# A two-layer adaLN network on one core: the chunked linear-attention layer and the last linear layer as one phase with one list of slots

## The chip, the core and the metric

The kernel runs on one core of a Trainium2 chip. The metric is the device time of one launch in microseconds (us). Before the change it is 2140.87 us, the median of three runs (2138.34 to 2157.05).

The names of the engines: PE multiplies matrices (PEld is its weight load, which overlaps), DVE, ACT and POOL work on vectors, and SP issues the DMAs. Each engine runs its own list of instructions in order and meets the others at semaphores.

## The reference

Sixteen batch elements of 512 rows and 256 columns pass through two layers. Each layer has two halves, and each half is `x = x + gate * f(layernorm(x) * (1 + c) + s)`, with gate, c and s computed per element from a small input.

```python
x = x + ga * _L0_attn_ref(h, ...)      # causal softmax attention, 16 heads of 16
x = x + gb * _L0_ffn_ref(h, ...)       # 256 -> 1024 -> 256 with GELU, composed weights
x = x + ga * _L1_attn_ref(h, w_attn, w_proj)
x = x + gb * _L1_ffn_ref(h, W, b, lora_down, lora_up, down_aux, up_aux)
```

The change touches the last two. The third is causal linear attention: q and k pass elu + 1, and row t gets `sum_{u<=t} (q_t.k_u) v_u / (sum_{u<=t} q_t.k_u + 1e-6)`, which is then multiplied by w_proj. The fourth is one linear layer of 256 x 256 with a bias; its weight is W plus a product of four small matrices.

## The kernel before, in words

The program is a row of phases with a barrier of all engines between them: setup, softmax attention, weight composition, feed-forward, **chunked_phase** (L756, the third half-layer; tiles named lin_...) and **linear_phase** (L1616, the fourth; tiles named out_...). Between two phases x goes through HBM.

Products with weights run in fp32r as three passes over a value split in a high and a low part: hi x hi, hi x lo, lo x hi. So each activation is split by an engine before PE can use it.

In chunked_phase one body of the loop is one batch element b. PE follows a table, PLAN, of 28 entries (slot, name, part, offset, bank). Their names: hT transposes the normalised rows; qk (4 parts) and v (2) are the projections; kn transposes k; scores (4 parts) are the products inside chunks of 128 rows; kv sums up k and v over earlier chunks; values with `before` adds the chunk's own part and that of the earlier chunks; nrm (4) transposes the result so that it can be divided by its denominator; aT transposes the divided rows, and o (2) is the output projection. An offset of -1 or 1 means that the entry works on the element before or after b. Eight PSUM banks are in use: four for scores (st), one for values (pv), and three (gen0 to gen2) that all other entries share in turn. `bank_free` makes PE wait until the last reader of a bank is done.

The other engines' work hangs on the same table: `due` gives for each of 30 slots what an entry of PLAN asks of ACT, DVE or POOL some slots later. Within one slot the order is that of PLAN. So an engine's order in a body is fixed, and an instruction whose input is late holds up all behind it. The DVE steps that matter here: copy (L983, masks two of the four score tiles), feat (L1006 and L1015, elu + 1 from ACT's exp L928), sums (L994, after kv), nrm (L1024 to L1032, three operations), aT (L1037, the low parts, after ACT's high parts L959), o (L1045, times the gate). POOL masks the other two score tiles (L894) and adds x (L883).

`bodies` (L81) writes the bodies for b = -1, 0, 1, then a hardware loop that holds two elements per iteration (six iterations, b = 2 to 13), then b = 14, 15, 16.

linear_phase is a loop of the same form with a much shorter body: ACT normalises (L210) and modulates (L223, L229), PE transposes (L216), adds the bias by a matmul (L1775) and does 24 matmuls of 256 columns (L1781), DVE takes statistics (L180), makes the low part (L236), multiplies by the gate (L130) and adds x for one half of the rows, POOL for the other (L137). Ahead of it stand the loads of the weights and the chain that composes them (L1751 to L1756 and L1713 to L1728).

## Time and profile before

| | us |
|---|---|
| median of the runs | 2140.87 |
| profiled execution, own time | 2140.97 |
| its span | 2139.2 |

| stretch of the span | what runs | us |
|---|---|---|
| 1448 to 1469 | first body (b = -1) of chunked_phase | 21 |
| 1469.36 to 1967.63 | bodies 0 to 14 | 498.3 |
| 1967.63 to 2010.93 | body 15 and the end of chunked_phase | 43.3 |
| 2010.93 to 2040 | barrier, loads, weights and first element of linear_phase | 29 |
| 2040 to 2139.2 | its 16 elements | 99 |

A row of the timeline is one instruction or a merged run of equal ones: start, duration, engine, line, what is written and read, and, in brackets, how long the engine sat idle before it and what released it. "issue" stands for idle time in which the engine waited for no semaphore that the profile shows.

### The profile page before, as it was taken

The page shows a single profiled execution, that of the slowest core. Times are in us where ns is not written, and L with a number is a line of the kernel's source. Part 1 is how long each engine was busy: PE and PEld are TensorE (multiplying, and loading weights), DVE is VectorE, ACT ScalarE, POOL GpSimd, SP SyncE. Part 2 cuts the span into 40 slices and gives each one's busy share as a digit, 9 for nine tenths or more (in the row PEclk, how much of TensorE's full clock was granted, in tenths as well). Part 3 has the DMA queues.
Part 4 walks back from the last instruction along what each step waited for, and adds up shares of the span by engine and source line. Part 5 has one row for each costly group of instructions (what it writes and reads, how often), then busy time and mean ns, then how long its engine had stood idle before and what let it go on. Part 6 is the DMA issues. An engine that isn't in the chain of part 4 may idle for free. (4 is left out here: it accounts for less than half of the span.)

```text
span 2139.2 us, 50641 instructions
## 1 busy us (share of the span) xinstructions
PE 1894.1 (89%) x16538; PEld 1535.1 (72%) x16538; DVE 1436.8 (67%) x4213; ACT 1065.1 (50%) x2001; POOL 513.4 (24%) x787
## 2 busy tenths in 40 slices
PE   5799999999999999859699999997989898999477
PEld 3566767676667676547699999985878777778366
DVE  5578778787777787535466666664757665666388
ACT  1466666566656665524333333324545444555176
POOL 3323222222323222300011121112222222222233
PEclk8799999999999999979899999998999999999699
DMA  3544444444444444159611111001121111211333
GB/s 104 90 85 96 94 93 101 86 98 92 94 92 93 93 85 87 44 133 201 171 60 49 39 39 59 29 21 53 34 66 44 55 47 53 66 34 46 135 122 138
DMA packets 81180, 172.31 MB, mean 81 GB/s; under 512 B 19341, under 2 KB 31078, under 8 KB 80742
## 3 DMA queue, kind: packets, MB, share of 16 engines
q1 hardware_dynamic: 78950, 169.41, 31.9%
q8 instruction: 108, 1.77, 0.3%
q10 hardware_dynamic: 2048, 0.53, 0.1%
q14 instruction: 74, 0.61, 0.1%
HBM read 85.39 MB, written 33.62 MB: 56 GB/s over the span
## 5 line engine op out<-in xcount | busy, mean ns | idle before, releaser
L569 DVE CUSTOM_DVE_ANT_0 soft_nat<-soft_nat,soft_neg_mask 128x512 f32<-128x512 f32 (+3 forms) x1024 | 479.2, 517 | 144.2 <-PE soft_nat L642 130.1
L496 ACT ACTIVATE soft_pT<-soft_st 128x512 f32<-128x512 f32 x640 | 375.0, 598 | 321.6 <-PE soft_st L657 319.6
L474 POOL TENSOR_SCALAR_AFFINE_SELECT soft_pT<-soft_pT 128x256 f32<-128x256 f32 (+1 forms) x384 | 177.0, 482 | 612.7 <-ACT soft_pT L496 573.6
L657 PE MATMUL soft_st<-soft_pack 97*128 97x512 f32 (+3 forms) x1024 | 291.3, 346 | 26.7 <-DMA soft_pack<-soft_mrow 24.6
L642 PE MATMUL soft_nat<-soft_pack 96*128 96x512 f32 (+3 forms) x1024 | 283.4, 339 | 15.0 <-DVE soft_mcol L569 7.8
L642 PEld LDWEIGHTS soft_nat<-soft_pack 96*128 96x128 f32 x1024 | 176.4, 194 | 61.2 <-issue 27.1
L657 PEld LDWEIGHTS soft_st<-soft_pack 97*128 97x128 f32 x1024 | 166.8, 192 | 50.8 <-DMA soft_pack<-soft_mrow 44.5
L1535 ACT ACTIVATE ffn_g<-ffn_up 128x512 f32<-128x512 f32 x128 | 76.5, 598 | 221.8 <-PE ffn_up L1582 221.2
L671 PE MATMUL soft_pv<-soft_pT,soft_vaug 128*32 128x512 f32 (+3 forms) x2048 | 168.0, 446 | 1.5 <-ACT soft_oT L511 1.5
L894 POOL TENSOR_SCALAR_AFFINE_SELECT lin_pT<-lin_pT 128x512 f32<-128x512 f32 x128 | 78.6, 635 | 327.3 <-ACT lin_pT L916 327.1
L569 DVE DVE_READ_ACCUMULATOR2_ANT soft_mcol<- 128x1 f32 x1024 | 146.0, 143 | 0.0
L1595 PE MATMUL ffn_down<-ffn_w_hi,ffn_g_lo 128*128 128x256 f32 x512 | 144.9, 283 | 0.0
L1595 PE MATMUL ffn_down<-ffn_w_lo,ffn_g_hi 128*128 128x256 f32 x512 | 144.8, 283 | 0.0
L1595 PE MATMUL ffn_down<-ffn_w_hi,ffn_g_hi 128*128 128x256 f32 x512 | 144.3, 282 | 0.0
L983 DVE TENSOR_TENSOR lin_pT<-lin_st,lin_tri 128x512 f32<-128x512 f32 x128 | 82.4, 685 | 75.7 <-PE lin_st L1061 75.0
L671 PEld LDWEIGHTS soft_pv<-soft_pT,soft_vaug 128*32 128x32 f32 x2048 | 54.4, 110 | 103.5 <-issue 99.6
L1559 DVE CAST ffn_g_hi<-ffn_g 128x512 fp32r<-128x512 f32 x128 | 58.3, 456 | 103.6 <-ACT ffn_g L1535 103.6
L196 POOL TENSOR_TENSOR ffn_ln_rstd<-ffn_ln_veps,top_minus_half 128x4 f32<-128x4 f32 x16 | 18.5, 1157 | 377.2 <-DVE ffn_ln_veps L192 377.2
L1561 DVE TENSOR_TENSOR ffn_g_lo<-ffn_g,ffn_g_hi 128x512 fp32r<-128x512 f32 x128 | 103.3, 807 | 4.4
L1595 PEld LDWEIGHTS ffn_down<-ffn_w_hi,ffn_g_hi 128*128 128x128 f32 x512 | 97.6, 191 | 5.3
L1595 PEld LDWEIGHTS ffn_down<-ffn_w_lo,ffn_g_hi 128*128 128x128 f32 x512 | 97.6, 191 | 5.0
L1595 PEld LDWEIGHTS ffn_down<-ffn_w_hi,ffn_g_lo 128*128 128x128 f32 x512 | 97.6, 191 | 0.0
(239 smaller groups left out, 4326.3 us busy)
## 6 DMA issues: line engine op xcount, KB each, us to landing
soft_pack<-soft_split SPq DMA_DIRECT2D x768, 64.0 KB, 2.4
soft_ln_x<-in_x SPq DMA_DIRECT2D x16, 512.0 KB, 3.6
soft_xres<-in_x SPq DMA_DIRECT2D x16, 512.0 KB, 3.9
x_after<-soft_xres SPq DMA_DIRECT2D x16, 512.0 KB, 2.7
comp_raw<-in_b SPq DMA_DIRECT2D x32, 256.0 KB, 5.1
comp_raw<-in_a SPq DMA_DIRECT2D x32, 256.0 KB, 4.7
ffn_x<-x_after SPq DMA_DIRECT2D x16, 512.0 KB, 4.1
x_after<-ffn_x SPq DMA_DIRECT2D x16, 512.0 KB, 2.8
```

The costliest lines, as they stand in the source:

```text
L474: e.affine_select(out=part, in_=part, pattern=[[0, part.shape[1]], [1, P]], compare_op=ALU.is_ge, fill=0.0, base=0, channel_multiplier=-1) ...
L496: e.activation(dst, bank[:], ACT.Exp, scale=float(HD) ** -0.5).then_inc(s[f"exp{i}_done"], 1)
L569: mm = e.tensor_tensor_reduce(bank[:, at:at + keys], bank[:, at:at + keys], neg_mask[:, S - keys:S], 1.0, LOWEST, ALU.add, ALU.max, cols[: ...
L642: mm = e.matmul(bank[:, at:at + keys], pack[0:MAX_ROW, 0, hd, P * t:P * t + P], pack[0:MAX_ROW, 1, hd, 0:keys], start=(i == 0), stop=True, ...
L657: mm = e.matmul(bank[:, at:at + S - P * t], pack[0:rows, 1, hd, P * t:P * t + P], pack[0:rows, 0, hd, P * t:S], start=True, stop=True, ski ...
L671: mm = e.matmul(pv[32 * hd:32 * hd + 32, P * j:S], vaug[par][:, j, 4 * G + hd, :], pT[G % 2][:, sl, at:at + S - P * j], start=(j == 0), st ...
L894: e.affine_select(out=rows, in_=rows, pattern=[[0, T], [1, P]], compare_op=ALU.is_ge, fill=0.0, base=0, channel_multiplier=-1).then_inc(s[ ...
L983: e.tensor_tensor(pT[part % 2][:, i, :].rearrange("p (t x) -> p t x", t=T), st[i][:].rearrange("p (t x) -> p t x", t=T), tri[:].rearrange( ...
L1535: e.activation(g32[:, j % 2, :], up[j % 2][:], ACT.Gelu_apprx_tanh).then_inc(s["gelu_done"], 1)
L1559: e.tensor_copy(g[0][:, j % RING, :], g32[:, j % 2, :]).then_inc(s["g_hi_done"], 1)
L1561: e.tensor_tensor(g[1][:, j % RING, :], g32[:, j % 2, :], g[0][:, j % RING, :].bitcast(F32), ALU.subtract).then_inc(s["g_lo_done"], 1)
L1595: mm = e.matmul(bank[:, t % 2 * D:(t % 2 + 1) * D], g[z][:, j % RING, t * P:(t + 1) * P], w2[a][:, j, :], start=(i == 0 and j == 0 and t % ...
```

## The change

chunked_phase becomes tail_phase and takes the whole of linear_phase in. PLAN has 32 entries: the new ones are hT2 (two parts; transposes the normalised rows of the last half-layer) and out (two parts; bias and 24 matmuls), both with offset -2, so that body b finishes element b - 2. They share the three gen banks. The x between the two half-layers stays in SBUF (x2): POOL adds it (add), DVE takes its statistics, and POOL also does the last addition (add2). The old entries stand in another order and on other banks: qk 1 moves from slot 18 to 24, v and kn of the next element to the end, kv 0 from the end of a body to slot 2 of the next, kv 1 from slot 14 to 18. vaug has one buffer and not two. The weights are composed in the first body, with PE's small matmuls between its projections, and the first scores wait for them. `elements` writes bodies -1 to 3, a loop of five iterations with two elements each (b = 4 to 13), and bodies 14 to 17.

```diff
+def elements(e, n, body, first, last):
+
+
+
+    for b in range(-1, first):
+        body(b)
+    with e.Fori(0, (last - first) // 2) as i:
+        body(i * 2 + first)
+        body(i * 2 + (first + 1))
+    for b in range(last, n + 2):
+        body(b)
...
-    vaug = [m.sb(f"vaug{i}", [P, T, C, 2, 4, 32]) for i in range(2)]
+    vaug = m.sb("vaug", [P, T, C, 2, 4, 32])
...
-    PLAN = [(0, "scores", 0, 0, None), (1, "qk", 2, 0, 0), (2, "nrm", 3, -1, 1), (3, "qk", 3, 0, 2), (4, "values", 0, 0, None),
-            (6, "aT", 0, -1, 0), (6, "aT", 1, -1, 1), (7, "scores", 1, 0, None), (8, "kn", 1, 0, 2), (9, "nrm", 0, 0, 0),
-            (9, "o", 0, -1, 1), (10, "hT", 0, 1, 2), (11, "hT", 1, 1, 0), (12, "o", 1, -1, 1), (13, "values", 1, 0, None),
-            (14, "kv", 1, 0, 2), (15, "scores", 2, 0, None), (16, "nrm", 1, 0, 0), (17, "qk", 0, 1, 1), (18, "qk", 1, 1, 2),
-            (20, "values", 2, 0, None), (22, "v", 0, 1, 0), (23, "scores", 3, 0, None), (24, "nrm", 2, 0, 1),
-            (25, "kn", 0, 1, 2), (25, "v", 1, 1, 0), (27, "values", 3, 0, None), (28, "kv", 0, 1, 1)]
-    STATISTICS = (6, 8, 10, 12)
...
+    PLAN = [(0, "scores", 0, 0, None), (1, "nrm", 3, -1, 0), (1, "qk", 2, 0, 1), (2, "kv", 0, 0, 2), (3, "hT2", 0, -2, 0),
+            (4, "values", 0, 0, None), (5, "hT2", 1, -2, 1), (5, "qk", 3, 0, 2), (6, "aT", 0, -1, 0), (6, "aT", 1, -1, 1),
+            (7, "scores", 1, 0, None), (8, "nrm", 0, 0, 2), (9, "o", 0, -1, 0), (10, "hT", 0, 1, 1), (11, "hT", 1, 1, 2),
+            (11, "out", 0, -2, 0), (12, "out", 1, -2, 1), (13, "values", 1, 0, None), (14, "o", 1, -1, 2),
+            (15, "scores", 2, 0, None), (16, "kn", 1, 0, 0), (16, "nrm", 1, 0, 1), (17, "qk", 0, 1, 2), (18, "kv", 1, 0, 0),
+            (20, "values", 2, 0, None), (23, "scores", 3, 0, None), (24, "nrm", 2, 0, 1), (24, "qk", 1, 1, 2),
+            (25, "v", 0, 1, 0), (27, "values", 3, 0, None), (28, "v", 1, 1, 1), (29, "kn", 0, 1, 2)]
+    STATISTICS = (0, 4, 5, 6)
+    STATISTICS2 = (18, 18, 20, 20)
...
+    DVE_STEPS = {"scores": (("copy", 1),), "kv": (("sums", 1),), "hT": (("hT", 2),), "hT2": (("lo2", 3),), "nrm": (("nrm", 1),),
+                 "aT": (("aT", 2),), "o": (("o", 2),), "out": (("out", 2),), "qk": (("feat", 2),)}
...
+    FIRST = 4
...
+                e.wait_ge(s["y_done"], 2 * (b + 1))
+                e.dma_start(x_out[b], gated2[:]).then_inc(s["stored"], 16)
...
+                since(e, s["y_done"], 2 * (b - 1) + i + 1)
+                e.tensor_tensor(x2[:, rows, :], xres[:, rows, :], gated[:, rows, :], ALU.add).then_inc(s["x_done"], 1)
+
+            def add2(b, i):
+                rows = slice(2 * i, 2 * i + 2)
+                e.wait_ge(s["gated2_done"], 2 * b + i + 1)
+                e.tensor_tensor(gated2[:, rows, :], gated2[:, rows, :], x2[:, rows, :], ALU.add).then_inc(s["y_done"], 1)
...
-                    if slot_ == 16 and valid(b + 2, n):
+                    if slot_ == 11 and valid(b + 2, n):
                         norm.rsqrt(e, b + 2)
+                    if slot_ == 22 and valid(b - 1, n):
+                        norm2.rsqrt(e, b - 1)
...
-                    if slot_ in (13, 16) and valid(b - 1, n):
-                        i = (slot_ - 13) // 3
+                    if slot_ in (14, 16) and valid(b - 2, n):
+                        add2(b - 2, (slot_ - 14) // 2)
+                    if slot_ in (15, 18) and valid(b - 1, n):
...
-                    if slot_ in (20, 21, 22, 23) and valid(b + 2, n):
-                        norm.normalise(e, b + 2, slot_ - 20)
+                    if slot_ in (13, 14, 15, 16) and valid(b + 2, n):
+                        norm.normalise(e, b + 2, slot_ - 13)
+                    if slot_ in (23, 24, 25, 26) and valid(b - 1, n):
+                        norm2.normalise(e, b - 1, slot_ - 23)
...
+                        if step == "hT2":
+
+                            since(e, s["out_ready"], 2 * bb)
+                            norm2.modulate(e, bb, part, bank)
+                            norm2.modulate_hi(e, bb, part, bank, 0)
...
-                                since(e, s["pv_ready"], 4 * (bb - 1))
+                                since(e, s["pv_ready"], 4 * bb)
...
-                        if slot_ == 14:
+                        if slot_ == 10:
                             norm.variance(e, b + 2)
+                    if valid(b - 1, n):
+                        for t in range(T):
+                            if slot_ == STATISTICS2[t]:
+                                e.wait_ge(s["x_done"], 2 * (b - 1) + t // 2 + 1)
+                                norm2.statistics(e, b - 1, t)
+                        if slot_ == 21:
+                            norm2.variance(e, b - 1)
...
+                        if step == "lo2":
+                            norm2.lo(e, bb, part, 0)
+                        if step == "out":
...
+                            e.tensor_tensor(gated2[:, 2 * part:2 * part + 2, :], bank[:].rearrange("p (t d) -> p t d", t=2),
+                                            gate2[:, ds(bb, 1), :].to_broadcast([P, 2, D]), ALU.mult).then_inc(s["gated2_done"], 1)
...
+                if what == "hT2":
+                    norm2.transpose(e, bb, part, bank)
+                if what == "out":
+                    if part == 0:
...
+                    e.matmul(bank[:], pick[:], bias_rows[:].rearrange("p r d -> p (r d)"), start=True, stop=False,
+                             skip_group_check=True)
+                    for t in (2 * part, 2 * part + 1):
+                        for a, z in PASSES:
+                            for kc in range(C):
+                                mm = e.matmul(bank[:, t % 2 * D:(t % 2 + 1) * D], h2[z][:, kc, t * P:(t + 1) * P], w[a][:, kc, :],
+                                              start=False, stop=(a, z, kc) == (*PASSES[-1], C - 1), skip_group_check=True)
+                    mm.then_inc(s["out_ready"], 1)
...
+                if (what, part) == ("qk", 1):
+                    e.wait_ge(s["small_loaded"], 112)
+                    e.matmul(st[0][0:rank, 0:D], ldt[:], da[:], start=True, stop=True).then_inc(s["t1_ready"], 1)
...
-                if waiting is not None:
-                    before(b, waiting)
-
-            bodies(e, n, body)
+                    if isinstance(b, int) and b == -1:
+                        compose(what, part)
+
...
-def linear_phase(nc, m, n, x_in, x_out, w_t, bias, low_rank, gates, consts, mods):
...
-            chunked_phase(nc, m, n, mid[1], mid[2], weights, norm, gates[2], consts)
-        with Memory(nc, "out") as m:
-            linear_phase(nc, m, n, mid[2], out, a["w_lin"], a["bias"],
-                         (a["lora_down_t"], a["down_aux"], a["lora_up_t"], a["up_aux_t"]), gates[3], consts, pair(1, 1))
+            tail_phase(nc, m, n, mid[1], out, weights, norm, gates[2], consts, a["w_lin"], a["bias"],
+                       (a["lora_down_t"], a["down_aux"], a["lora_up_t"], a["up_aux_t"]), gates[3], pair(1, 1))
```

Here is how it moves the rows of DVE. First the stretch of a body of the loop from the low parts of aT (lin_aT_lo) to the product with the gate (lin_gated) that frees the bank of o. Before:

```order
L1015 SCALAR_TENSOR_TENSOR lin_kT<-lin_gen,lin_low 128x512
L177 ISA
L50 ISA
L180 BN_STATS lin_ln_stats<-lin_ln_x 128x6 x2
L1036 REGISTER_ALU
L1037 TENSOR_TENSOR lin_aT_lo<-lin_gen,lin_aT_hi 128x512 x2
L983 TENSOR_TENSOR lin_pT<-lin_st,lin_tri 128x512 x2
L180 BN_STATS lin_ln_stats<-lin_ln_x 128x6
```

And now (written-out body; names lose their numbers, so lin_ln_h_lo is here the low part of the new normalisation):

```order
L1136 SCALAR_TENSOR_TENSOR lin_kT<-lin_gen,lin_low 128x512
L250 TENSOR_TENSOR lin_ln_h_lo<-lin_ln_h,lin_ln_h_hi 128x512
L1158 TENSOR_TENSOR lin_aT_lo<-lin_gen,lin_aT_hi 128x512 x2
L1093 TENSOR_TENSOR lin_pT<-lin_st,lin_tri 128x512 x2
L1145 TENSOR_SCALAR lin_den<-lin_gen 128x16
L1147 RECIPROCAL lin_rec<-lin_den 128x16
L1153 TENSOR_TENSOR lin_on<-lin_gen,lin_rec 128x4x4x16
L203 BN_AGGR lin_ln_mv<-lin_ln_stats 128x2 x4
L205 TENSOR_SCALAR lin_ln_minus_mean<-lin_ln_mv 128x4
L206 TENSOR_SCALAR lin_ln_veps<-lin_ln_mv 128x4
L1166 TENSOR_TENSOR lin_gated<-lin_gen,lin_gate 128x512
```

The new low part stands ahead of lin_aT_lo, and the six operations of the variance ahead of lin_gated.

Second, DVE around the sums of the earlier chunks (lin_sums), for the second pair of score parts. Before:

```order
L1045 TENSOR_TENSOR lin_gated<-lin_gen,lin_gate 128x512
L988 REGISTER_ALU
L994 TENSOR_TENSOR lin_sums<-lin_gen,lin_own 128x768
L983 TENSOR_TENSOR lin_pT<-lin_st,lin_tri 128x512 x2
L1024 TENSOR_SCALAR lin_den<-lin_gen 128x16
L1026 RECIPROCAL lin_rec<-lin_den 128x16
L1032 TENSOR_TENSOR lin_on<-lin_gen,lin_rec 128x4x4x16
```

Now:

```order
L1093 TENSOR_TENSOR lin_pT<-lin_st,lin_tri 128x512 x2
L1145 TENSOR_SCALAR lin_den<-lin_gen 128x16
L1147 RECIPROCAL lin_rec<-lin_den 128x16
L1153 TENSOR_TENSOR lin_on<-lin_gen,lin_rec 128x4x4x16
L194 BN_STATS lin_ln_stats<-lin_x 128x6 x2
L1127 TENSOR_SCALAR lin_low<-lin_ex 128x512
L1136 SCALAR_TENSOR_TENSOR lin_qT<-lin_gen,lin_low 128x512
L1104 TENSOR_TENSOR lin_sums<-lin_gen,lin_own 128x768
L194 BN_STATS lin_ln_stats<-lin_x 128x6 x2
L203 BN_AGGR lin_ln_mv<-lin_ln_stats 128x2 x4
```

The sums moved from ahead of the copy of scores 2 to behind that copy, nrm 1, two statistics and the features of the projection that PE does just before kv.

## Rows read from the trace of the kernel before

**Rows 1.** Windows of core 0: start:end, length, busy us (count) per engine, PE clock, DMA share, GB/s.
```profile
1683.40:1714.50 31.10, 30.25 (x440) 25.75 (x439) 21.66 (x49) 17.55 (x32) 8.62 (x12) 1.00 0.18 57
...
2040.00:2134.00 94.00, 73.75 (x530) 66.84 (x529) 85.66 (x206) 68.72 (x116) 37.61 (x44) 0.97 0.39 140
```
**Rows 2.** Timeline of POOL: the same operation in three bodies one after another.
```profile
1683.41 1.02 POOL L196 TENSOR_TENSOR lin_ln_rstd<-lin_ln_veps,top_minus_half 128x4 f32<-128x4 f32 x1 [2.72 <-DVE lin_ln_veps L192]
...
1714.53 1.02 POOL L196 TENSOR_TENSOR lin_ln_rstd<-lin_ln_veps,top_minus_half 128x4 f32<-128x4 f32 x1 [2.72 <-DVE lin_ln_veps L192]
...
1752.06 1.02 POOL L196 TENSOR_TENSOR lin_ln_rstd<-lin_ln_veps,top_minus_half 128x4 f32<-128x4 f32 x1 [2.72 <-DVE lin_ln_veps L192]
```
**Rows 3.** Timeline of PE at a loop edge of chunked_phase.
```profile
1592.11 1.17 PE L1061 MATMUL lin_st<-lin_qT,lin_km 32*128 32x128 f32 x32 [2.37 <-issue]
...
1596.06 1.21 PE L1117 MATMUL lin_gen<-lin_ln_h_hi,lin_w_hi 128*128 128x512 f32 x2 [2.79 <-issue]
```
**Rows 4.** Timeline of POOL in linear_phase: three elements.
```profile
2102.06 1.02 POOL L196 TENSOR_TENSOR out_ln_rstd<-out_ln_veps,top_minus_half 128x4 f32<-128x4 f32 x1 [3.70 <-DVE out_ln_veps L192]
...
2108.60 1.02 POOL L196 TENSOR_TENSOR out_ln_rstd<-out_ln_veps,top_minus_half 128x4 f32<-128x4 f32 x1 [3.70 <-DVE out_ln_veps L192]
...
2114.90 1.02 POOL L196 TENSOR_TENSOR out_ln_rstd<-out_ln_veps,top_minus_half 128x4 f32<-128x4 f32 x1 [3.70 <-DVE out_ln_veps L192]
```
**Rows 5.** Timeline of PE in linear_phase: both bias matmuls of an element, and eight transposes.
```profile
2050.84 0.48 PE L1775 MATMUL out_out<-out_bias_rows,out_pick 128*128 128x512 f32 x1
...
2052.59 0.40 PE L1775 MATMUL out_out<-out_bias_rows,out_pick 128*128 128x512 f32 x1
...
2105.79 1.09 PE L216 MATMUL out_hT<-top_ident,out_ln_n 128*128 128x128 f32 x8 [0.65 <-ACT out_ln_n L210]
```
**Rows 6.** Timeline of a straight body of chunked_phase, from aT to o.
```profile
1634.72 1.04 PE L1139 MATMUL lin_gen<-top_ident,lin_on 128*128 128x128 f32 x8
...
1637.26 1.29 DVE L1037 TENSOR_TENSOR lin_aT_lo<-lin_gen,lin_aT_hi 128x512 fp32r<-128x512 f32 x2 [1.54 <-ACT lin_aT_hi L959]
1637.59 1.09 ACT L916 ACTIVATE lin_pT<-lin_st 128x512 f32<-128x512 f32 x2
...
1638.00 0.66 PE L1104 MATMUL lin_gen<-top_ident,lin_oT 128*128 128x128 f32 x4 [0.66 <-DVE lin_aT_lo L1037]
1638.36 1.23 POOL L894 TENSOR_SCALAR_AFFINE_SELECT lin_pT<-lin_pT 128x512 f32<-128x512 f32 x2 [6.67 <-ACT lin_pT L916]
1638.46 1.28 DVE L983 TENSOR_TENSOR lin_pT<-lin_st,lin_tri 128x512 f32<-128x512 f32 x2
...
1639.99 0.16 DVE L1024 TENSOR_SCALAR lin_den<-lin_gen 128x16 f32<-128x16 f32 x1
...
1640.47 0.42 DVE L1032 TENSOR_TENSOR lin_on<-lin_gen,lin_rec 128x256 f32<-128x256 f32 x1
```
**Rows 7.** Timeline of the same body: sums, exp and features.
```profile
1627.66 0.96 DVE L994 TENSOR_TENSOR lin_sums<-lin_gen,lin_own 128x768 f32<-128x768 f32 x1 [1.89 <-PE lin_gen L1072]
...
1631.21 0.60 ACT L928 ACTIVATE lin_ex<-lin_gen 128x512 f32<-128x512 f32 x1 [0.43 <-PE lin_gen L1117]
1631.84 0.43 DVE L1006 TENSOR_SCALAR lin_low<-lin_ex 128x512 f32<-128x512 f32 x1 [0.84 <-ACT lin_ex L928]
1632.38 0.69 DVE L1015 SCALAR_TENSOR_TENSOR lin_qT<-lin_gen,lin_low 128x512 f32<-128x512 f32 x1
```
**Rows 8.** Groups by line from 1350 us on: busy us, mean ns of one, idle before.
```profile
L210 ACT ACTIVATE lin_ln_n<-lin_ln_x,lin_ln_nmr,lin_ln_rstd 128x256 f32<-128x256 f32 x64 | 34.6, 591 | 0.0
...
L236 DVE TENSOR_TENSOR out_ln_h_lo<-out_ln_h,out_ln_h_hi 128x512 fp32r<-128x512 f32 x32 | 21.8, 713 | 3.6 <-ACT out_ln_h_hi L229 3.6
```
**Rows 9.** Timeline: first scores of bodies 0 and 15 on PE, and chunked_phase's last store.
```profile
1469.36 1.17 PE L1061 MATMUL lin_st<-lin_qT,lin_km 32*128 32x128 f32 x32
...
1967.63 1.17 PE L1061 MATMUL lin_st<-lin_qT,lin_km 32*128 32x128 f32 x32
...
2010.93 0.34 SPq L844 DMA_DIRECT2D x_after<-lin_xres  x1
```

More of the change, by code:

```diff
@@ L175, in statistics @@
         if t == 0:
-            if not self.stream:
+            if self.loads:
                 e.wait_ge(self.s["x_loaded"], 16 * (b + 1))
@@ L752, in _, with tail_phase @@
             bodies(e, n, body)
-def chunked_phase(nc, m, n, x_in, x_out, weights, norm, gates, consts):
+def tail_phase(nc, m, n, x_in, x_out, weights, norm, gates, consts, w_t, bias, low_rank, gates2, mods2):
     k = consts
@@ L856, in body @@
                     e.dma_start(gate[:], gates[ds(b - 1, 1), :].to_broadcast([P, D])).then_inc(s["gate_loaded"], 16)
-            bodies(e, n, body)
-            store(n - 1)
+                if isinstance(b, int) and b == 1:
+                    e.dma_start(gate2[:], gates2.rearrange("(o b) d -> o b d", o=1).to_broadcast([P, n, D])).then_inc(
+                        s["gate2_loaded"], 16)
+                if valid(b - 2, n):
+                    store(b - 2)
+            elements(e, n, body, FIRST, n - 2)
             e.wait_ge(s["stored"], 16 * n)
@@ L959, in body @@
                             e.activation(aT[0][:, part, :], bank[:], ACT.Copy).then_inc(s["aT_hi_done"], 1)
-            bodies(e, n, body)
+            elements(e, n, body, FIRST, n - 2)
         @block.vector
@@ L1048, in body @@
                                             ALU.mult).then_inc(s["gated_done"], 1)
-            bodies(e, n, body)
+            elements(e, n, body, FIRST, n - 2)
         @block.tensor
@@ L1075, in states, with values @@
                 mm.then_inc(s["kv_ready"], 1)
-            def values(b, g, par):
+            def values(b, g):
                 c, ev = g // 2, g % 2
@@ L1152, in shared, with compose, body @@
                     mm.then_inc(s["o_ready"], 1)
-            def body(b, par, half_b):
-                waiting = None
+            def compose(what, part):
+                if (what, part) == ("qk", 1):
+                    e.wait_ge(s["small_loaded"], 112)
+                    e.matmul(st[0][0:rank, 0:D], ldt[:], da[:], start=True, stop=True).then_inc(s["t1_ready"], 1)
+                if (what, part) == ("v", 0):
+                    e.wait_ge(s["t1_done"], 1)
+                    e.matmul(st[0][0:ud, 0:D], lut[:], t1[:], start=True, stop=True).then_inc(s["t2_ready"], 1)
+                if (what, part) == ("v", 1):
+                    e.wait_ge(s["t2_done"], 1)
+                    for c in range(C):
+                        mm = e.matmul(st[1][:, c * D:(c + 1) * D], t2[:, c * P:(c + 1) * P], uat[:], start=True, stop=True)
+                    mm.then_inc(s["w_ready"], 1)
+            def body(b):
                 for j, (at, what, part, off, bank) in enumerate(PLAN):
-                    if what != "kv" and waiting is not None:
-                        before(b, waiting)
-                        waiting = None
                     if not valid(b + off, n):
@@ L1164, in body @@
                     if what == "scores":
+                        if isinstance(b, int) and (b, part) == (0, 0):
+                            e.wait_ge(s["whole_done"], 1)
                         scores(b, part)
                     elif what == "values":
-                        values(b, part, par)
-                        waiting = part
+                        values(b, part)
+                        before(b, part)
                     elif what == "kv":
-                        states(b + off, part, par if off == 0 else 1 - par, gen[bank])
+                        states(b + off, part, gen[bank])
                     else:
                         shared(what, part, b + off, gen[bank])
-                if waiting is not None:
-                    before(b, waiting)
-            bodies(e, n, body)
+                    if isinstance(b, int) and b == -1:
+                        compose(what, part)
+            elements(e, n, body, FIRST, n - 2)
 def setup_phase(nc, m, n, c_in, wmod_in, logits_in, consts, mods, gates, picked, weights, norm):
```

290 lines of the change are left out of this document (103 added, 187 removed).

## Prediction, written before the result was known

> **What bounds the kernel now.** I read the windows first. In a straight body of chunked_phase (one without a loop edge) PE is busy 30.25 of 31.1 us at a granted clock of 1.00, DVE 21.7, ACT 17.6 [rows 1]: PE is the bound, with little air. In linear_phase PE is busy 73.75 of 94 us and DVE 85.7, so there DVE is nearly the bound and PE idles between elements [rows 1]. The timeline then gives the periods. One operation of POOL recurs after 31.12 us, then after 37.53 us [rows 2]; the second interval crosses the end of a loop iteration. PE shows why: before the first two groups of the new iteration it sits idle for 2.37 and 2.79 us with "issue" as the reason, and the group behind them takes 1.21 us [rows 3]. An edge of the large loop so costs 6.4 us in this pair. In linear_phase the same comparison gives 6.54 and 6.30 us, an edge of 0.24 us and about 6.4 us per element [rows 4].
>
> The stalls of a straight body are few. From the start of aT to the start of nrm 0 lie 3.28 us, of which 0.66 us is a wait for DVE's low part, and o starts 0.69 us after nrm [rows 6]; all in all I count about 1.4 us per body.
>
> **The change part by part.** First the PE work that comes into a body. The two halves of out start 1.75 us apart (2052.59 less 2050.84), so both are 3.5 us; the eight transposes are 1.09 us with the last one's tail, about 0.9 us from start to start [rows 5]. That is 4.4 us per element, on an engine that has less than 1 us free: on the path in full. What it replaces is 6.4 us per element [rows 4]. If nothing else happened a body would be 31.1 + 4.4 = 35.5 us.
>
> Second, the waits. I walked one straight body with the durations of the rows and the new order of each engine. A reader starts about 0.2 us after PE's group ends, other hops are 0.03 to 0.1 us (ACT's exp ends at 1631.81, DVE starts at 1631.84 [rows 7]). Groups of PE not in the rows are sized from start to start in the same body: qk 1.5, kv 0.8, values 1.0, `before` 0.8, scores 1.1, nrm 0.4, o 1.6, v 1.6 (estimates from that body of 31.1 us).
> (a) `before` 0 needs the sums of kv 0, and DVE makes them behind the features of qk 2. From the end of qk 2: 0.2 + exp 0.60 + low 0.43 + feature 0.69 + sums 0.96, with hops 3.1 us [rows 7]. PE has kv, one transpose group and values to do meanwhile, 0.8 + 0.45 + 1.0. Stall 0.8 us; before, kv stood far ahead.
> (b) o 0 needs both low parts of aT. ACT is busy with the second modulation of the new normalisation when qk 3 ends, so its exp ends 1.0 us after aT starts; then low and feature 1.2 [rows 7], the new low part 0.71 [rows 8], aT's low parts 1.29 [rows 6]: 4.3 us. PE has aT 1.0, scores 1.1 and nrm 0.4. Stall 1.8 us with a short one ahead of nrm, against 1.1 before.
> (c) out 0 uses the bank of o 0, which DVE frees by the product with the gate. Behind the low parts stand the copy of scores (1.28), nrm's three operations (0.90, from 1639.99 to 1640.89) [rows 6], six small operations of the variance (0.65) and the product (0.7). That is 3.5 us against o and two transposes, 2.5 us. Stall 1.0 us, against 0.3 before.
> (d) `before` 2 is like (a), with two statistics and no transposes in between: 3.2 less 0.8 and 1.0, stall 1.4 us, none before.
> (e) values 3 wait for POOL's mask of scores 3, which follows ACT's copy, and that is now queued behind two rows of the new normalisation. These wait for POOL's rstd (1.02 [rows 2]) after DVE's variance. A mask is done 2.0 us after its copy starts (1637.59 to 1639.59) [rows 6]. Stall 0.45 us.
> Sum 5.5 us against 1.4: 4.0 more. So **a straight body is 39.5 us**, 8.4 more than now.
>
> Each stall can be smaller, to nothing if its late engine is in truth early, and the sum can't be below PE's work, so a body lies between 35.5 and, with each hop 0.1 us longer in every chain, about 41. I take 39.5, as the walk closes on itself: with the buffers and queues as it leaves them the next body starts the same.
>
> What I cost at nothing: ACT gets 4 x 0.59 of normalisation [rows 8] and four modulations, DVE statistics and gate, POOL two more adds; their sums stay at two thirds of a body or less. SP's loads and stores lie 10 us or more ahead of their readers; x no longer passes through HBM between the halves. The single vaug buffer makes v's copy wait for `before` 3, which puts km 0.8 us behind it; scores 0 start 1.9 us behind it (v and kn of PE cover that, and if v were gone the next scores would wait about 1.5 us).
>
> The sum, against the profiled execution (2140.97 us; the median of the runs is 2140.87, so no correction):
> - Weights composed in body -1: three small products of PE, two copies and one addition of DVE in series ahead of the first scores. No row here is the same; 3 to 5 us from copies of 0.4 and an addition of 0.7, I take +3.7.
> - Bodies 0 and 1 have no out yet but most of the stalls: +6.5 for both.
> - Bodies 2 to 14, thirteen of them: 13 x 8.4 = +109.2.
> - The large loop has five iterations and not six, so four edges and not five: -6.4.
> - From the first scores of body 15 to the end. Before, 2139.2 - 1967.6 = 171.6 us [rows 9], with barrier, weights and sixteen elements. After: body 15 is a body without the next element's work (7.4 us less, of which about 4 come back as waits that it covered), 36 us; body 16 with nrm, aT, o and the out of element 14, partly at the low clock, 20 us; then the last element's chain in series: gate 0.7, add 1.3, statistics and variance 1.5, rstd 1.3, normalise 2.4, transposes 1.6, modulate 3.1, low 0.7, both out at the low clock 5.8, gate and add 2, store 4, 25 us. 81 us, -90.9.
> Sum +22.1: **2163 us**, 1.0% over the runs before. I call it slower, but only just: within 1% (2119 to 2162) is about what a measurement of this kernel can't tell from no change.
>
> On the loop edge a page speaks against large bodies. The rows show 6.4 us for a loop of 69 us and 0.24 for one of 13 us [rows 2 to 4]. If the cost grew with the loop's length, four edges at 6.4 x 79/69 = 7.3 would be 3.7 us more than in my sum; if a far jump costs its fetch whatever the length, the sum stands. The Trainium skill, page "Runtime: NRT & Kernel Launch", section "Instruction fetch mechanics", says the latter: a taken branch to a target outside the two pages held makes the engine wait for a fetch of the target. The trace agrees with its short and its long loop; which holds for a longer one no run here shows.
>
> **The rivals.**
> *Not slower: the stalls are not there.* If DVE and ACT run ahead of PE as in the body now, where the longest stall is 0.66 us [rows 6], a body is 35.5 us. Then 13 x 4.4 = 57, first bodies +2, weights +3.7, edge -6.4, end -96: 2101 us. For it speaks that DVE would be busy only about 27 of 35.5 us; against it, that all five waits come from an instruction put into an ordered queue ahead of one that PE needs at once. It decides at a body of 37.8 us (31.1 + (109.2 - 22.1)/13), stalls of 3.7 us in all: below that the change gains.
> *Much slower: the clock falls in each body.* Stalls (b) and (c) lie 3 us apart, 2.8 us idle in 5.5. At a loop edge 5.2 us idle in 7 brought the half clock for a few groups, and of the edge's 6.4 us some 1.2 us is slowness and not idleness [rows 2, 3]; 1.5 us per body is 20 us, 2183. Against it: linear_phase has PE idle a fifth of the time and still 0.97 [rows 1].
> *It does not do what it says*, for example a first body that waits for the small loads: 10 us once, 2173, hardly more.
>
> **How the numbers follow.** The walk holds: 0.68, spread about evenly around 2163 by 15 us, so 0.33 within 1%, 0.34 slower, 0.01 faster. Stalls away: 0.20, faster. Clock or a longer chain: 0.10, slower. The rest 0.02, slower. So faster 0.21, same 0.33, slower 0.46. The range reaches from 2115 (a body of 35.8, nearly all stalls away) to 2188 (a body of 41.4, above the upper bound of the walk); below it lies the greater part of the first rival, some 0.15, and above it 0.04. The likeliest case alone would be 2143 to 2185.
>
> **What would show it.** The time between the first scores of two bodies without an edge: 39.5 us, or 35.5 for the first rival. PE idle ahead of `before` 0 and 2 with lin_sums as releaser, ahead of o 0 with lin_aT_lo, ahead of out 0 with lin_gated, ahead of values 3 with lin_pT of POOL. A granted clock of 1.00 in a straight body; 0.9 would be the second rival. Four large-loop edges of 6 to 7 us. From the first scores of body 15 to the end 81 us. Wrong would make it above all a queue of DVE or ACT that is less full than walked, as 1 us per body is 13 us of the time.

## The result

Over twenty runs each, before takes 2142.78 us and the changed kernel 2128.89 us: ratio 0.9941, 95% interval 0.9924 to 0.9957. That is 0.6% faster, inside the range and inside the 1% called no change, but on the other side of before than the forecast (2163 us). The profiled execution of after has a span of 2119.7 us against 2139.2; its time of 2121.4 us is the shortest of the twenty, so the two traces lie 19.5 us apart where the medians lie 13.9.

Windows of after: a straight body, the second body of an iteration with the loop edge at its end, the body behind the edge, and the time from the first scores of body 15 on (columns as in [rows 1]).

```profile
1607.00:1645.60 38.60, 34.39 (x472) 29.29 (x468) 25.45 (x62) 21.99 (x40) 12.91 (x16) 1.00 0.15 46
1645.60:1686.30 40.70, 34.84 (x474) 29.55 (x472) 25.51 (x62) 23.98 (x44) 12.89 (x16) 1.00 0.13 44
1686.30:1725.20 38.90, 34.68 (x472) 29.56 (x472) 25.47 (x62) 20.81 (x37) 12.91 (x16) 1.00 0.13 46
2039.70:2119.70 80.00, 49.69 (x531) 42.53 (x529) 30.25 (x69) 25.37 (x45) 20.00 (x22) 0.80 0.08 29
```

A straight body takes 38.6 us, PE is busy 34.4 of it, and the body with the edge is only 2 us longer, with the clock at 1.00 throughout. PE's stalls in a straight body, from its timeline:

```profile
1731.21 0.94 PE L1217 MATMUL lin_pv<-lin_qT,lin_sums 128*128 128x128 f32 x6 [0.42 <-DVE lin_sums L1104]
1737.96 0.47 PE L1286 MATMUL lin_gen<-lin_w_hi,lin_aT_hi 128*128 128x256 f32 x2 [1.23 <-DVE lin_aT_lo L1158]
1741.08 0.50 PE L1266 MATMUL lin_gen<-lin_bias_rows,lin_pick 128*128 128x512 f32 x1 [0.53 <-DVE lin_gated L1166]
1754.48 0.94 PE L1217 MATMUL lin_pv<-lin_qT,lin_sums 128*128 128x128 f32 x6 [1.40 <-DVE lin_sums L1104]
1760.35 1.08 PE L1208 MATMUL lin_pv<-lin_pT,lin_vaug 128*32 128x128 f32 x32 [0.45 <-issue]
```

These are the five places of the walk, with 4.0 us together. The last one has no releaser in its row, but POOL's mask of these scores ends at 1760.26 us, just ahead of it:

```profile
1759.03 1.23 POOL L957 TENSOR_SCALAR_AFFINE_SELECT lin_pT<-lin_pT 128x512 f32<-128x512 f32 x2 [1.78 <-ACT lin_pT L983]
```

The loop edge, which in before had two stalls and then slow groups [rows 3], has one and goes on at full clock:

```profile
1686.31 1.17 PE L1182 MATMUL lin_st<-lin_qT,lin_km 32*128 32x128 f32 x32 [1.82 <-issue]
1687.41 0.66 PE L1225 MATMUL lin_gen<-top_ident,lin_oT 128*128 128x128 f32 x4
1687.82 0.71 PE L1238 MATMUL lin_gen<-lin_ln_h_hi,lin_w_hi 128*128 128x512 f32 x2
```

First PE work of the phase, first scores of body 0 and of body 15 (the latter two answer to [rows 9]):

```profile
1444.08 1.94 PE L230 MATMUL lin_gen<-top_ident,lin_ln_n 128*128 128x128 f32 x8 [7.25 <-PEq L67]
...
1466.30 1.17 PE L1182 MATMUL lin_st<-lin_qT,lin_km 32*128 32x128 f32 x32 [0.30 <-DVE lin_whole L1061]
...
2039.75 1.17 PE L1182 MATMUL lin_st<-lin_qT,lin_km 32*128 32x128 f32 x32
```

In what follows the cost of an edge is the time between the first scores of the body ahead of it and of the second body behind it, less two straight bodies (31.08 us in before, 38.57 in after); it is read from one profiled execution of each kernel. Before: 7.7, 6.8, 6.5, 8.0, 7.3, together 36.3 us. After: 2.4, 2.3, 1.9, 2.1, together 8.7 us.

### The profile page after: what moved, and what is told of

Read it like the earlier page. It is cut to its first block and busy times, and to the rows that moved or that the text cites. A ratio compares the mean times of both kernels' runs of the same rounds, so it can differ in the third digit from the quotient of the medians.

```text
span 2119.7 us, 50121 instructions
## 1 busy us (share of the span) xinstructions
PE 1877.7 (89%) x16538; PEld 1520.3 (72%) x16538; DVE 1402.9 (66%) x4197; ACT 1066.3 (50%) x2001; POOL 538.9 (25%) x802
## 3 DMA queue, kind: packets, MB, share of 16 engines
q8 instruction: 97, 1.59, 0.3%
## 5 line engine op out<-in xcount | busy, mean ns | idle before, releaser
L656 PE MATMUL soft_nat<-soft_pack 96*128 96x512 f32 (+3 forms) x1024 | 283.2, 338 | 13.9 <-DVE soft_mcol L583 9.5
```

What stands on the lines that cost most here:

```text
L656: mm = e.matmul(bank[:, at:at + keys], pack[0:MAX_ROW, 0, hd, P * t:P * t + P], pack[0:MAX_ROW, 1, hd, 0:keys], start=(i == 0), stop=True, ...
```

## The experiments

Two theories on the edge came out of the traces. PE's code comes over DMA in packets of 16 KB (97 packets, 1.59 MB in the queue table of after: packets, MB, share of the DMA engines):

```profile
q8 instruction: 97, 1.59, 0.3%
```

The Trainium skill, page "Runtime: NRT & Kernel Launch", section "Instruction fetch mechanics", gives blocks of 16 KiB or 256 instructions, fetched in order and anew at a far jump. The packets agree in size, and in the kernels without this loop (e4 and e5 below) the trace has 257 and 256 records of PE per packet. *Traffic*: in before SP issues 1.66 MB from 7 to 1 us ahead of the first scores behind the edge, in after the same 12 to 18 us ahead, and the code packets share the DMA engines with that. *Page* (the expectations call such a block of code a page): what counts is how many instructions lie between the jump's target and the end of its block.

**e1, before with small transfers in its loop.**

```diff
-                e.dma_start(x_out[b], xres[:])
+                e.dma_start(x_out[b][0:16, 0:1, 0:16], xres[0:16, 0:1, 0:16])
```

(and so for both loads of x and the gate)

> The kernel before; inside the loop of chunked_phase the four transfers of a body (two loads of x, one store, the gate) move 16 x 16 values each instead of 1.66 MB in all, at the same places and with the same semaphores, and linear_phase reads the x from before chunked_phase, so the elements of the loop are not computed. PE's list is the same to the instruction. Theory 'traffic': an edge of the large loop cost about 7.2 us before (33.45 + 36.29 against 2 x 31.1 us) because the code that PE has to fetch at the jump shares the DMA engines with the 1.66 MB that SP issues from 7 us ahead of the edge to 1 us ahead; after the change these transfers lie 14 us from it and an edge costs 1.2 to 1.7 us. It expects the second stall (1.7 to 2.8 us) and the half clock gone, a pair of bodies with an edge of 62.2 + 1.5 to 2.5 us, and 2143 - 5 x 5.5 = about 2116 us. Theory 'layout': the edge depends on where the jump and its target stand in the code, which the change moved. It expects pairs of 69.7 us as before and 2143 us.

Measured: 2135.74 us, ratio 0.997 (0.9954 to 0.9985). The edges cost 6.2, 5.7, 6.2, 6.2, 5.8 us, together 30.1. So traffic is 1.2 us of 7.3 per edge, and neither theory as written holds: both stalls stay, and the cost is lower. Without the traffic the code packets can be seen alone. DMA throughput in 40 slices, here of 1586 to 1599 us (0.325 us each); 50 is one 16 KB packet:

```profile
GB/s 0 0 0 0 3 1 2 0 50 0 0 0 0 0 0 0 0 0 50 0 0 0 0 0 0 0 0 0 0 0 0 0 0 50 0 0 0 0 0 0
```

The same of after, 1681 to 1694 us:

```profile
GB/s 0 0 0 0 0 0 0 50 0 0 0 0 0 0 0 0 0 50 0 0 0 0 0 0 0 0 0 0 0 0 0 0 0 50 0 0 0 0 0 0
```

Both have one packet some 2.7 us ahead of the first scores (1591.54 and 1686.31) and a second one 3.1 to 3.3 us behind it, just after they began. In e1 PE stops in front of the projection and goes on 3.56 us after the first scores; in after PE has work until the packet is there. The third packet comes 5.5 and 5.7 us after the first scores, though e1 stood still 2.4 us of it; at two other edges of after it comes at 7.4 and 7.5 us. What starts it isn't shown.

**e2 and e3, after with 2 MB of loads that nobody reads, at the edge and at the boundary without a jump.**

```diff
+                if extra:                       # first (e2) or second (e3) body of an iteration
+                    e.wait_ge(s["st_ready"], b * 4)
+                    for j in range(4):
+                        e.dma_start(spare[:, j], x_in[j]).then_inc(s["spare_loaded"], 16)
```

> The changed kernel; in the first body of each loop iteration SP also loads four elements of x (2 MB) to a spare tile that nobody reads, as soon as PE has done the last scores of the body before, some 9 us ahead of the first scores, so across the loop edge. PE's list is the same. Traffic: the four edges go from about 1.5 us to 6 or 7, a second stall appears behind scores 0, +18 to +22 us: about 2149 us. Layout: the edges stay at 1.5 us, 2129 us.

> The control to the one above: the same 2 MB in the second body of each iteration, so around the boundary of two bodies that has no jump. Traffic: PE fetches ahead in a straight line there and has time, 2129 us within 3, no stall ahead of scores 0. If such loads slow a body for another reason (late x, a busy DMA for the normal loads), it is slower by the same amount as the kernel with the loads at the edge, and that would not be the edge.

Measured: e2 2132.59 us (ratio to before 0.997, 0.9944 to 0.9996), edges 5.1, 2.4, 5.0, 4.9, together 17.4; e3 2129.69 us (0.9935, 0.991 to 0.9961), edges 2.1, 2.4, 2.4, 3.5. So loads across the edge cost 2.2 us per edge and 0.4 us elsewhere; both forecasts for e2, 2149 and 2129 us, missed. The first stall grows, but no second one of 2 us appears:

```profile
1688.09 1.17 PE L1192 MATMUL lin_st<-lin_qT,lin_km 32*128 32x128 f32 x32 [3.00 <-issue]
```

At three of the four edges of e2 the first stall is 2.8 to 3.0 us, and PE runs at half clock for some 3 us behind it: of the 2.8 us by which these three are dearer than an edge of after, 1.3 are the stall and 1.5 the clock.

**e5 and e4, after and before with their last large loop written out.**

```diff
-    with e.Fori(0, (last - first) // 2) as i:
-        body(i * 2 + first)
-        body(i * 2 + (first + 1))
+    for b in range(-1, n + 2):
+        body(b)
```

> The changed kernel with all bodies of the tail phase written out, no loop: the price of four edges by itself. By the trace of after they cost 1.2 to 1.7 us each: 2129 - 6 = 2123 us. By the prediction's 6.4 us each it would be 2129 - 26 = 2103 us. If straight code of this length has fetches of its own that aren't hidden, it is 2129 or more.

> The kernel before with all bodies of chunked_phase written out, no loop there; linear_phase keeps its own. The first-scores times of before give 69.7 us for a pair with an edge against 62.2 for two straight bodies, so five edges are 36 us: 2142 - 36 = about 2106 us. The changed kernel without its loop measured 2120 us. If that holds, one phase with one list is 14 us slower than two phases once no edge is in either, and the gain of the change is wholly in its edges. The rival (the edges of before are only partly due to the loop, the rest to x passing through HBM) gives 2115 us or more.

Measured: e5 2120.14 us (0.9885, 0.9849 to 0.992), e4 2102.43 us (0.9791, 0.9759 to 0.9823). Every body then takes the same, in e4 31.08 and in e5 38.58 us:

```profile
1604.04:1635.12 31.08, 30.23 (x440) 25.75 (x439) 21.72 (x49) 17.55 (x32) 8.60 (x12) 1.00 0.19 57
```

```profile
1612.03:1650.61 38.58, 34.60 (x473) 29.56 (x473) 25.46 (x62) 22.21 (x41) 12.84 (x16) 1.00 0.13 46
```

From the first scores of body 0 to the end e4 takes 633.9 us (2115.7 less 1481.8) and e5 646.4 (2118.0 less 1471.6). Without edges the one phase loses 12 us by the traces and some 18 by the medians (four runs each, e4's from 2098 to 2118 us). The gain of the change is in its edges alone.

**e6, e7, e9, e12, e13: the same programs with PE's loop moved.**

```diff
+                if isinstance(b, int) and b == -1:
+                    for _ in range(160):        # two of these waits are one instruction
+                        e.wait_ge(s["qk_ready"], 1)
```

> The kernel before with 80 more instructions on PE ahead of the loop (waits already met, after body -1), so that the loop's first instruction stands 80 places later in the code; work, waits and transfers are the same. Theory 'page': the code comes in blocks of 16 KB (108 packets, 1.77 MB in the profile's queue table); in before the target of the jump stands some 70 instructions ahead of the end of its block, PE gets there 1.2 us after it starts again and waits 1.7 to 2.8 us for the next block, then runs at half clock. Shifted, some 240 instructions of the block are ahead: the second stall and the half clock go, an edge costs 2.5 to 3.5 us and not 7.2: about 2121 us. Rival 'length': the loop is as long as before and its edge stays at 7 us: 2142 us, plus 2 to 4 us for the added waits in both.

> The changed kernel with 50 more such instructions on PE ahead of its loop. By the page theory its loop starts some 90 instructions ahead of the end of a block, so that PE gets there 2.7 us after its start and waits only 0.37 us (seen ahead of the products of kv). Shifted, 40 are left, all of them in the first scores: a second stall of 2 to 3 us within or right after scores 0, an edge of 4.5 to 7 us in place of 2.3: +9 to +19 us, 2138 to 2148 us. Rival 'length': 2129 us, plus 1 to 3 for the added waits.

> The kernel before with 192 such instructions ahead of its loop: the end of the target's block comes some 130 instructions after the target, where the changed kernel with 50 added had no second stall. Page: a first stall of 2.0 to 2.6 us, a second of at most 1 us, no half clock, a pair of bodies of 62.2 + 3 to 4 us instead of 69.7. Rival 'length' or 'this loop always': 69.7 us. The added waits cost about 19 us once, so only the trace's edges are read.

> The changed kernel with 130 more instructions of PE (waits already met) ahead of its loop. In the trace the code comes in packets: one for the target of the jump some 2.8 us before PE goes on, the next one 3.3 to 4.1 us behind it, and a third about 1.6 us after PE has entered the second block. From the third, PE reached the end of the first block some 70 instructions after the target in before (1.2 us, second stall), some 170 in after (4.1 us, none), some 130 with 50 added (none). Theory 'page': with 130 added it is some 40, inside the first scores, so PE stops there 2 to 3 us, which no earlier run of the changed kernel has: edge 5 to 7 us, not 2.3. Rival 'the changed loop has no second stall for another reason': the edge stays at 2.3 to 4 us with one stall. The added waits cost 8 to 13 us once, ahead of the loop, so the time itself is read less than the trace.

> The changed kernel with 190 instructions added ahead of its loop. With 130 added, PE stopped 0.76 us in the middle of the six matmuls of qk 2, 88 instructions after the target, where no wait stands; so the end of the block was there, and the next block came 3.2 us after the first scores began. With 190 it is 28 instructions after the target, inside scores 0, reached after 0.5 us. Theory 'page': a stop of 2.2 to 3 us inside the first scores, with half clock behind it, and a pair of bodies of 77.2 + 5 to 7 us (82 to 84) in place of 79.5. Rival: something else in the new loop spares it, the pair stays under 81.5 us.

| | instructions added | end of block behind target | edges, us | stall ahead of first scores | second stall |
|---|---|---|---|---|---|
| before | 0 | 70 | 7.7 6.8 6.5 8.0 7.3 | 2.3 to 2.6 | 1.7 to 2.8 |
| e6 | 80 | about 246 | 5.7 6.5 5.6 0.1 5.4 | 3.6 to 4.1, none at the fourth | none |
| e12 | 192 | about 134 | 4.4 2.7 2.7 2.4 2.7 | 2.3 to 2.6 | none |
| after | 0 | about 218 | 2.4 2.3 1.9 2.1 | 1.3 to 1.8 | none |
| e7 | 50 | about 168 | 5.3 2.5 5.3 2.0 | 3.2, 1.8, 3.2, 1.4 | none |
| e9 | 130 | 88 | 3.2 3.0 4.2 3.1 | 1.5 to 2.0 | 0.8, 0.5, none, 0.7 |
| e13 | 190 | 28 | 7.7 6.3 7.4 7.2 | 1.5 to 1.9 | 2.0 to 2.6 |

The 70, 88 and 28 go by where PE stops (the trace has 67, 83 and 22 records of PE up to there, so they are good to some six); the others follow by the number added, with 256 to a block. Their times: e6 2139.62 us (0.9978, 0.9951 to 1.0006), e7 2141.2 (0.9979, 0.9953 to 1.0006), e12 2143.28 (1.0003, 0.998 to 1.0025), e9 2146.45 (1.0026, 1.0003 to 1.005), e13 2165.94 (1.0117, 1.0052 to 1.0181, two runs); they hold the added waits, 8 us for 80 and 20 for 192, so the edges are read from the traces. Three expectations were off. For e6 it was an edge of 2.5 to 3.5 us, and four of five took 5.4 to 6.5: the second stall went as forecast, but the first one grew and the half clock stayed. For e7 it was a second stall of 2 to 3 us, and there is none; its time came out in the range forecast for another reason, the longer first stall. For e9 it was a stall of 2 to 3 us, and the longest is 0.76. In the last two I had put the end of after's first block 50 instructions too early. The stop itself shows where it is, in the middle of six matmuls in a row that wait for nothing. PE in e9:

```profile
1706.75 0.40 PE L1238 MATMUL lin_gen<-lin_ln_h_hi,lin_w_lo 128*128 128x512 f32 x1
1707.91 0.50 PE L1238 MATMUL lin_gen<-lin_ln_h_hi,lin_w_lo 128*128 128x512 f32 x1 [0.76 <-issue]
```

In e12, the kernel before, the second stall of [rows 3] is gone at every edge and the half clock at four of the five:

```profile
1754.35 1.17 PE L1061 MATMUL lin_st<-lin_qT,lin_km 32*128 32x128 f32 x32 [2.55 <-issue]
1755.45 0.73 PE L1117 MATMUL lin_gen<-lin_ln_h_hi,lin_w_hi 128*128 128x512 f32 x2
```

In e13, the changed kernel, they are there: 32 score matmuls are cut in 10 and 22, 2.58 us apart, and what follows takes nearly twice its time.

```profile
1712.66 0.70 PE L1182 MATMUL lin_st<-lin_qT,lin_km 32*128 32x128 f32 x10 [1.74 <-issue]
1715.95 1.66 PE L1182 MATMUL lin_st<-lin_qT,lin_km 32*128 32x128 f32 x22 [2.58 <-issue]
1717.54 1.11 PE L1225 MATMUL lin_gen<-top_ident,lin_oT 128*128 128x128 f32 x4
```

Its throughput from 1707.5 to 1720.5 us shows the second block's packet at 1713.2, 2.7 us ahead of the restart, and a packet at 1708.2, ahead of that of the target at 1709.8:

```profile
GB/s 0 0 50 0 0 0 0 50 0 0 0 0 0 0 0 0 0 50 0 0 0 0 0 0 0 0 0 0 0 0 50 0 0 0 0 0 0 0 0 0
```

So for the second stall the page theory holds in both kernels. It does not explain the longer first stall of e6 and of half the edges of e7. PE in e6:

```profile
1605.71 1.17 PE L1061 MATMUL lin_st<-lin_qT,lin_km 32*128 32x128 f32 x32 [3.91 <-issue]
1606.81 1.09 PE L1117 MATMUL lin_gen<-lin_ln_h_hi,lin_w_hi 128*128 128x512 f32 x2
```

There two packets come within 0.1 us of each other (e6, 1601.5; 0.6 us at its last edge, up to 0.4 in e7), so the target seems to be fetched together with, or behind, the block that would have followed the jump. That is argued from the packets and not tested by itself. Nor is it tested why the first stall is 0.8 us shorter in after (1.3 to 1.8 us) than in before (2.3 to 2.6).

The second row shows what else e6 pays: 1.09 us for a pair of matmuls that takes 0.7 us elsewhere. Windows of the same edge, the clock behind POOL's entry:

```profile
1607.10:1610.30 3.20, 3.20 (x11) 2.54 (x11) 1.13 (x2) 1.51 (x3) 1.23 (x2) 0.50 0.00 0
1611.00:1620.00 9.00, 8.06 (x106) 6.45 (x105) 6.81 (x17) 4.81 (x10) 1.23 (x2) 1.00 0.01 2
```

So a single stall of 3.9 us was followed by the lower of the two clock levels (granted 0.50, 1.2 GHz), and the clock is a cost of its own. An edge of before, 7.3 us on average, is 2.4 us of first stall, 2.3 of second and 2.5 besides, nearly all of it slow work. One of after, 2.2 us, is 1.6 of stall and 0.6 besides, at full clock.

**e14, both causes in the changed kernel.** The edits of e13 and e2 together.

> The same with the 2 MB of loads that SP issues across the edge, which by themselves made a pair of bodies 1 to 2.5 us longer. Theory 'page and traffic': both add up, 77.2 + 7 to 9 us, so an edge of the changed loop costs as much as one of before (7.2) or more, of the same two stalls. If the traffic only delays what is waited for anyway, it is no longer than the run before.

Measured: 2172.33 us in two runs (1.0147, 1.0087 to 1.0206), edges 8.2, 7.6, 8.6, 8.1; e13 had 7.7, 6.3, 7.4, 7.2. Page and traffic add, and traffic is again 1 us.

```profile
1798.81 0.85 PE L1192 MATMUL lin_st<-lin_qT,lin_km 32*128 32x128 f32 x10 [2.50 <-issue]
1801.52 1.66 PE L1192 MATMUL lin_st<-lin_qT,lin_km 32*128 32x128 f32 x22 [1.86 <-issue]
```

**e15, before with 96 instructions added.**

> The kernel before with 96 instructions added ahead of its loop, so that by the places found so far the loop begins some 25 instructions after the start of a block and ends 2016 after it, within eight blocks of 256. Theory 'held': after the first iteration nothing is fetched, as in one iteration of the run with 80 added; the edges cost under 1 us each, five of them 36 us less than before, and the added waits about 10 us once: 2142 - 36 + 10 = 2116 us. Rival: the block ahead is fetched all the same and pushes out the first; edges as with 80 added, 5.6 us each: 2142 - 8 + 10 = 2144 us.

Measured: 2143.07 us (0.9985, 0.9961 to 1.0009), edges 6.4, 6.3, 5.3, 6.4, 6.3, nine packets in each iteration. The theory 'held' falls. (An iteration of before has 1819 instructions of PE in the trace and not the 1990 that I counted; either would end within eight blocks here.)

**e8, e10, e11: are the stalls of the body what the walk says?**

```diff
-                 "hT": (("hT", 2),), "hT2": (("lo2", 3),)
+                 "hT": (("hT", 2),), "hT2": (("lo2", 4),)
-                    for step, part, bb, bank in due(DVE_STEPS, b, slot_):
+                    for step, part, bb, bank in sorted(due(DVE_STEPS, b, slot_), key=lambda x: x[0] != "sums"):
```

> The changed kernel without its loop (2120 us measured), and two changes to DVE's order: within a slot the sums of kv come first, ahead of the features, and the low part of the second normalisation comes one slot later, behind the low parts of aT. By the prediction's walk this takes away the stall ahead of 'before' 2 (1.4 us measured in a body), the one ahead of 'before' 0 (0.4) and 0.7 of the 1.2 ahead of o 0: a straight body of 38.6 - 2.3 = 36.3 us, and 2120 - 14 x 2.3 = about 2088 us. If the features that now come later hold up others (km, scores, kn), the body stays above 37.5 and the time above 2105 us.

Measured: 2111.21 us (0.9834, 0.9801 to 0.9867), a body of 38.02 us. A body of 36.3 us was expected. The stalls went as expected ('before' 2 from 1.4 to 0.2, o 0 from 1.2 to 0.6), but a wait of 1.56 us ahead of values 3, where after has 0.45, took most of it back, with 0.4 us ahead of a transpose. ACT, POOL and PE in e8:

```profile
1717.92 1.09 ACT L219 ACTIVATE lin_ln_n<-lin_x,lin_ln_nmr,lin_ln_rstd 128x256 f32<-128x256 f32 x2 [2.36 <-POOL lin_ln_nmr L207]
1718.92 1.06 ACT L978 ACTIVATE lin_pT<-lin_st 128x512 f32<-128x512 f32 x2
...
1719.66 1.23 POOL L952 TENSOR_SCALAR_AFFINE_SELECT lin_pT<-lin_pT 128x512 f32<-128x512 f32 x2 [1.78 <-ACT lin_pT L978]
...
1720.99 1.08 PE L1203 MATMUL lin_pv<-lin_pT,lin_vaug 128*32 128x128 f32 x32 [1.56 <-issue]
```

ACT idles 2.36 us for POOL's result with the copy that PE needs queued behind. e10 puts that copy first.

```diff
-                    if slot_ in (23, 24, 25, 26) and valid(b - 1, n):
-                        norm2.normalise(e, b - 1, slot_ - 23)
+                    if slot_ in (25, 26, 27, 28) and valid(b - 1, n):
+                        norm2.normalise(e, b - 1, slot_ - 25)
```

> The changed kernel without its loop and with DVE's two changes (2111 us, body 38.02), and ACT's four rows of the second normalisation two slots later, so behind its copy of scores 3. In that kernel values 3 waited 1.56 us for POOL's mask: ACT's copy stood behind rows that waited for POOL's rstd until 1717.92, while PE's scores 3 were done at 1716.1. Theory 'queue': the 1.56 us go, a body of 36.5 us, 2111 - 14 x 1.5 = 2090 us. Rival: PE then waits for hT2 or v instead, as those rows are later; a body of 37.5 or more, 2104 us.

Measured: 2086.66 us (0.9744, 0.9708 to 0.978), a body of 36.6 us:

```profile
1675.90:1712.50 36.60, 34.73 (x474) 29.54 (x474) 25.01 (x62) 22.40 (x41) 12.67 (x16) 1.00 0.15 49
```

> The kernel of the run before, and the loops over elements of the softmax and the feed-forward phase written out too. The loop of the softmax phase is as long on PE as that of chunked_phase (1914 against 1990 instructions by count); if its six or so edges cost 2 to 7 us each, it gains 15 to 40 us. The loop of the feed-forward phase has 683 instructions; if its edges are as cheap as those of linear_phase (0.24 us, 196 instructions) it gives nothing. Together about 2065 us; 2090 if no edge there costs anything.

e11 sets `pairs` to 0 in `bodies`. Measured: 2073.08 us (0.9679, 0.9661 to 0.9696), 8 us above what was expected. The two other loops give 13.6 us. It is the best of all, 3.2% under before.

## Why the prediction was wrong

By the two traces, in us against before:

| term | predicted | measured |
|---|---|---|
| start of body 0 | +3.7 | -3.1 |
| bodies 0 and 1 | +6.5 | +5.3 |
| bodies 2 to 14, straight part | +109.2 | +97.5 |
| edges | -6.4 | -27.6 |
| from body 15 on | -90.9 | -91.6 |
| sum | +22.1 | -19.5 |

Of the -27.6 us the fifth edge that is no longer there is 7.3, as forecast in kind; the other 20.3 come from four edges at 2.2 us each, which the sum left at their old price.

- **The edges: the step that failed.** "An edge of the large loop so costs 6.4 us", and four of them for five, -6.4. One pair of bodies gave the price where five gave 7.3 on average, and it was carried over to a new loop as a constant; there an edge costs 2.2. PE waits for two code blocks, and the second wait is hidden if PE has enough instructions left in the first block. In before these were 70, in after some 218 (e12, e13). The half clock is a further 2 us or so of before's edge and absent in after; it often goes with the second stall, but e6 kept it without one. The loads at before's edge make up 1 us more (e1, e14).
- On the weighing of the Trainium skill's page: the sum was said to stand if a jump costs its fetch whatever the loop's length. Length indeed decides nothing here, as e13 costs 7.2 and after 2.2 with the same loop. But place in the block does, and the argument asked for length only.
- **Straight bodies: right mechanism, sizes off.** PE's work came in as said (34.4 to 34.6 against 30.23, +4.3 for 4.4). All five stalls stand where the walk put them, with 0.4, 1.2, 0.5, 1.4 and 0.45 us for 0.8, 1.8, 1.0, 1.4 and 0.45: the three early ones were too long, by 1.4 us together. Against that the stalls of a body of before were counted as 1.4 us, while its own window leaves 0.85 (31.10 less 30.25 [rows 1]). So the stalls add 3.2 us and not 4.0, a body takes 38.6 and not 39.5 us, and thirteen of them are 12 us. That alone would have left the forecast within 1% of before.
- **Weights in body -1: too dear.** From the first transposes to the first scores after takes 22.2 us and before 21.1 (1469.36 less 1448.30 us, where its first transposes start), so 1.2 us and not 3.7. The other 4.2 us of that line come from earlier phases, which the change leaves alone and which vary: in e2, e3 and e7, the same up to there, the first transposes start at 1444.7, 1449.8 and 1453.3 us.
- **From body 15 on: right**, 79.95 for 81 us, at a clock of 0.80. Its parts fit too: PE is done with body 16 at 2093.9 us, 54 us for the two bodies and 56 forecast, and the last element takes 26 for 25.
- **The rivals.** "The stalls are not there" fell: the time came out below before though a body takes 38.6 us, more than the 37.8 that were to decide. With the edges as measured the point of decision is 40 us (38.57 + 19.5/13). "The clock falls in each body" fell too: 1.00, though PE idles 1.2 and 0.5 us close together. The kernel did what it says.
- With the edges out of both, the change is slower, as forecast for the rest of the sum (e4, e5). That the time lies inside the range is luck: its low end stood for bodies near 35.8 us, and they take 38.6.

## What to carry over

Before a loop edge is priced, look at its stalls one by one: one ahead of the first instruction is the jump, one some dozens of instructions later is the next code block, and that one moves with any edit ahead of the loop. Then look at the clock behind them, as it is a cost of its own. A gain of that kind belongs to no idea in the change; compare both kernels without their loops to see what the idea is worth. When an instruction that waits for another engine stands ahead of a copy that the bottleneck needs, put the copy first, and look for the next stall behind the one removed before counting the gain.

## What the runs showed that was not expected

- Waits already met cost PE about 0.1 us per instruction (8.1 us for 80, 20.2 for 192).
- In e6 one of five edges cost nothing. From 1800 to 1866 us none of PE's code packets was moved, where each other iteration has nine, and the body ahead of that edge looks like any straight one:

```profile
1774.90:1806.00 31.10, 30.23 (x439) 25.75 (x438) 21.68 (x49) 17.56 (x32) 8.62 (x12) 1.00 0.17 57
```

  So PE ran an iteration, 1819 instructions by the trace, without a fetch; what made that possible once, and not in e15, stays open.
- The half clock needs no second stall. Of the 31 edges with a single stall in the runs above, the 14 where it lasted 2.8 to 4.1 us (e2, e6, e7, e15) all had the lower level behind it. Of the 17 where it lasted 1.3 to 2.6 us, 14 went on at full clock and three did not (1.7 us in e3, 2.0 in e9, 2.6 in e12). At full clock an edge costs 0.2 us (kernel before) or 0.6 us (changed kernel) besides its stalls, at the lower level 1.3 to 2.6 us more than that. With two stalls of 1.5 to 1.9 and 2.0 to 2.6 us (e13) it always came, with 1.5 to 1.7 and 0.5 to 0.8 us (e9) it did not.
